# Score stacks filled straight from the product parts, in a two-layer attention and recurrence kernel

### What is the reference?

```python
# layer 0, per batch; C = 128 channels, T = 256 positions
q = layer_norm(transpose(x + pos)); kv = layer_norm(transpose(ctx + pos))
Q, K, V = split(q @ Wq), split(kv @ Wk), split(kv @ Wv)          # 16 heads of 8
ctx = softmax(Q @ K.T / sqrt(8)) @ V
r = ctx @ Wo + q
x = r + gelu(layer_norm(r) @ W1 + b1) @ W2 + b2                  # back to (128, 256)
# layer 1, per batch: 128 steps, 256 channels
xn = layer_norm(x); x5 = xn + shift(xn) * (mix + tanh(...) @ maa_w2)
r, k, v, w, g = projections of x5
s_t = k_t v_t + w_t * s_(t-1);  out_t = r_t (u k_t v_t + s_(t-1))   # a scan over the steps
x = x + (group_norm(out) * g) @ Wo.T
x = x + sigmoid(xr @ Fr.T) * (relu(xk @ Fk.T)**2 @ Fv.T)
```

### Which lines change?

There are now three pairs of stacks in SBUF and no DRAM tensor for them. Each of the twelve transfers of a batch writes its part straight into its rows of a stack, every eighth partition. The wait for free stacks moves to these transfers and looks three batches back instead of two. The columns in which the maxima are kept are reordered, so that one guard row of all heads goes with one transfer, two transfers per batch instead of four. The zero fills of the Q stacks move from POOL to DVE, ahead of DVE's own fills, three in number; POOL fills three K stacks. Both tables of places are new throughout; two lines of each are shown.

```diff
-SCORE_ROWS = PRODUCTS * D0
+ROW_STEP = 8
 BEGIN = {
-    "a": (0, 516, 1450, 2311, 3056, 3784, 4503, 5224),
-    "g": (1541, 2452, 3232, 3965, 4632, 5355, 6096, 6856),
+    "a": (0, 775, 1694, 2612, 3307, 4048, 4781, 5504),
+    "g": (2764, 3761, 4542, 5282, 6010, 6741, 7563, 8294),
...
 AT = {
     "a": {
-        "SP": {"load": 0, "spill": (530, 598, 956), "stack": 1021},
-        "PE": {"centre": 615, "var": 686, "spread": 756, "qk": 788, "v": 815},
+        "SP": {"load": 0, "spill": (1811, 2125, 2361)},
+        "PE": {"centre": 1680, "var": 1756, "spread": 1796, "qk": 1818, "v": 1901},
...
-        q_stack = two("q_stack", [128, H0 // 2, T], BF16)
-        k_stack = two("k_stack", [128, H0 // 2, T], BF16)
+        q_stack = [sb(f"q_stack{n}", [128, H0 // 2, T], BF16) for n in range(3)]
+        k_stack = [sb(f"k_stack{n}", [128, H0 // 2, T], BF16) for n in range(3)]
...
-        stacks = nc.dram_tensor("stacks", (2, 2, 2 * D0, PRODUCTS, H0 // 2, T), BF16, kind="Internal").ap()
...
                     if a := due(at, "SP", "spill", part):
+                        if a.n == 0:
+                            sp.wait_ge(s_setup, SETUP)
+                        if a.n >= 3:
+                            sp.wait_ge(s_score_t, (a.n - 2) * H0)
                         sp.wait_ge((s_high, s_middle, s_parts)[part], a.n + 1)
-                        for side, which in enumerate((Q_ROWS, K_ROWS)):
+                        for side, (dst, which) in enumerate(((q_stack, Q_ROWS), (k_stack, K_ROWS))):
                             for row in range(PRODUCTS)[which[part]]:
-                                sp.dma_start(stacks[a.p, side, :, row], parts[:, part, side, :]).then_inc(s_spilled[a.p], 16)
-                if a := due(at, "SP", "stack"):
-                    if a.n == 0:
-                        sp.wait_ge(s_setup, SETUP)
-                    if a.n >= 2:
-                        sp.wait_ge(s_score_t, (a.n - 1) * H0)
-                    sp.wait_ge(s_spilled[a.p], dma(a, 12))
-                    for side, dst in enumerate((q_stack, k_stack)):
-                        for e in range(2):
-                            sp.dma_start(dst[a.p][64 * e:64 * e + SCORE_ROWS, :, :],
-                                         stacks[a.p, side, e * D0:(e + 1) * D0].rearrange("d r i t -> (d r) i t")).then_inc(s_stacked[a.p], 16)
+                                sp.dma_start(dst[a.ring][row:128:ROW_STEP, :, :], parts[:, part, side, :]).then_inc(s_stacked[a.p], 16)
                 if g := due(at, "SP", "guard"):
                     sp.wait_ge(s_guard_c, g.n + 1)
                     for part in range(2):
-                        for e in range(2):
-                            row = 64 * e + TOP_ROWS + part
-                            sp.dma_start(q_stack[g.p][row:row + 1, :, :], guard[e:H0:2, part, :]
-                                         ).then_inc(s_guard_in[g.p], 16)
+                        sp.dma_start(q_stack[g.ring][TOP_ROWS + part:128:64, :, :], guard[:, part, :]).then_inc(s_guard_in[g.p], 16)
...
-                            pe.wait_ge(s_stacked[g.p], dma(g, 4))
+                            pe.wait_ge(s_stacked[g.p], dma(g, 12))
...
-                        act.wait_ge(s_spilled[1 - a.p], dma(BATCHES[a.n - 1], 12))
+                        act.wait_ge(s_stacked[1 - a.p], dma(BATCHES[a.n - 1], 12))
...
+            for n in range(3):
+                pool.memset(k_stack[n][:, :, :], 1.0).then_inc(s_setup, 1)
             for p in range(2):
-                pool.memset(k_stack[p][:, :, :], 1.0).then_inc(s_setup, 1)
-                pool.memset(q_stack[p][:, :, :], 0.0).then_inc(s_setup, 1)
...
         def _(dve):
+            for n in range(3):
+                dve.memset(q_stack[n][:, :, :], 0.0).then_inc(s_setup, 1)
             for p in range(3):
                 dve.memset(v_pad[p][:, :, :, :], 0.0).then_inc(s_pads, 1)
...
-                        dve.tensor_reduce(top[:, :, head], a_score[head % 2][:, :].rearrange("p (a t) -> p a t", a=2), AX.X, ALU.max
+                        dve.tensor_reduce(top[:, :, H0 // 2 * (head % 2) + head // 2], a_score[head % 2][:, :].rearrange("p (a t) -> p a t", a=2), AX.X, ALU.max
```

More of the change, by code:

```diff
@@ L64 @@
     "a": {
-        "SP": {"load": 0, "spill": (530, 598, 956), "stack": 1021},
-        "PE": {"centre": 615, "var": 686, "spread": 756, "qk": 788, "v": 815},
-        "ACT": {"dev": 608, "affine": 706, "high": 723, "v_pad": 766, "middle": 1051},
-        "POOL": {"zsum": 588, "rstd_a": 1069},
-        "DVE": {"var_a": 682, "nrm": 726, "left": 834, "parts": 1072},
+        "SP": {"load": 0, "spill": (1811, 2125, 2361)},
+        "PE": {"centre": 1680, "var": 1756, "spread": 1796, "qk": 1818, "v": 1901},
@@ L70 @@
+        "ACT": {"dev": 1778, "affine": 1840, "high": 1857, "v_pad": 1948, "middle": 2151},
+        "POOL": {"zsum": 1497, "rstd_a": 1749},
+        "DVE": {"var_a": 1755, "nrm": 1791, "left": 1898, "parts": 2191},
     },
     "g": {
-        "SP": {"guard": 12},
-        "PE": {"top": (0, 7, 44, 44, 133, 150, 201, 228, 266, 295, 305, 324, 342, 364, 373, 385), "guard": 411},
-        "DVE": {"top": (3, 8, 83, 86, 130, 153, 202, 271, 282, 282, 317, 325, 349, 373, 383, 385), "guard": 408},
+        "SP": {"guard": 385},
@@ L75 @@
+        "PE": {"top": (0, 10, 49, 102, 153, 154, 204, 230, 261, 262, 284, 295, 328, 353, 375, 382), "guard": 428},
+        "DVE": {"top": (53, 59, 119, 128, 157, 166, 206, 227, 247, 256, 283, 317, 341, 342, 360, 379), "guard": 439},
     },
     "r": {
-        "SP": {"values": 0, "v_rep": (0, 117)},
[3 rows of a table removed]
-        "DVE": {"norm1": 109, "xh1": 151, "sx1": 201, "mix": (354, 367, 389), "mixed": 403, "ruk": 667, "gate": 1032, "scan": (685, 755),
-            "rst_high": 790},
+        "SP": {"values": 0, "v_rep": (196, 229)},
[3 rows of a table added]
@@ L83 @@
+        "DVE": {"norm1": 35, "xh1": 108, "sx1": 223, "mix": (280, 291, 293), "mixed": 306, "ruk": 609, "gate": 452, "scan": (601, 705),
+            "rst_high": 717},
     },
     "o": {
[L85 to L89, removed]
+        "SP": {"store": 1996},
@@ L90 @@
+        "PE": {"bonus": 0, "read": (26, 38), "turn_read": 59, "turn_att": 307, "o_wo": 346, "turn2": 434, "ff_in": 580, "ff_out": 637},
+        "ACT": {"read": 26, "ag": 278, "xt2": 456, "kk": 630},
+        "POOL": {"hrs": 233, "rstd2": 436},
+        "DVE": {"heads": 130, "attn": 271, "agg": 308, "x2": 355, "xh2": 379, "xkr": 435, "y": 630, "yo": 673},
     },
     "h": {
-        "PE": {"scores": (0, 38, 91, 91, 106, 126, 150, 163, 201, 268, 311, 342, 344, 352, 388, 400), "sums": (131, 343, 417, 425), "turn_sums": 455,
-            "turn_ctx": 498, "wo": 509, "h_centre": 562, "h_var": 567, "h_spread": 628, "ffn1": 696, "ffn2": 716},
@@ L94 @@
[L94 to L97, removed]
+        "PE": {"scores": (0, 7, 108, 108, 114, 163, 189, 215, 233, 254, 305, 306, 334, 344, 363, 385), "sums": (143, 333, 393, 441),
+            "turn_sums": 475, "turn_ctx": 496, "wo": 516, "h_centre": 547, "h_var": 604, "h_spread": 662, "ffn1": 696, "ffn2": 729},
@@ L98 @@
+        "ACT": {"probs": (34, 47, 151, 154, 172, 183, 184, 214, 234, 242, 254, 260, 279, 332, 366, 471), "sums": 476, "ctxn": 540, "h_dev": 624,
+            "fn": 715, "to_gelu": 671, "gelu": 737, "to_exp": 759},
+        "POOL": {"rstd_h": 572},
+        "DVE": {"ctxq": 464, "res": 538, "var_h": 587, "nrm_h": 652, "x1": 731},
     },
@@ L276, in build @@
         s_const, s_weights, s_initial, s_zero, s_setup, s_pads = (sem(n) for n in ("s_const", "s_weights", "s_initial", "s_zero", "s_setup", "s_pads"))
-        s_x_in, s_spilled, s_stacked, s_guard_in, s_v_out, s_stored = (
-            two_sems(n) for n in ("s_x_in", "s_spilled", "s_stacked", "s_guard_in", "s_v_out", "s_stored"))
+        s_x_in, s_stacked, s_guard_in, s_v_out, s_stored = (
+            two_sems(n) for n in ("s_x_in", "s_stacked", "s_guard_in", "s_v_out", "s_stored"))
         (s_zsum, s_centred, s_dev, s_var, s_vareps, s_rstd, s_spread, s_nrm, s_qkvn, s_qk, s_v, s_high, s_left, s_middle, s_parts,
@@ L440, in _ @@
                             mm = pe.matmul(a_score[head % 2][:, j * T:(j + 1) * T],
-                                           q_stack[g.p][e:e + TOP_ROWS, head // 2, j * 128:(j + 1) * 128],
-                                           k_stack[g.p][e:e + TOP_ROWS, head // 2, :], start=True, stop=True)
+                                           q_stack[g.ring][e:e + TOP_ROWS, head // 2, j * 128:(j + 1) * 128],
+                                           k_stack[g.ring][e:e + TOP_ROWS, head // 2, :], start=True, stop=True)
                         mm.then_inc(s_scored, 1)
@@ L453, in _ @@
                         if turn == 0:
-                            pe.wait_ge(s_guard_in[h.p], dma(h, 4))
+                            pe.wait_ge(s_guard_in[h.p], dma(h, 2))
                             if h.n >= 1:
@@ L461, in _ @@
                             mm = pe.matmul(h_score[head % 2][:, j * T:(j + 1) * T],
```

(8 more changed lines are left out.)

### What does the profiler show before the change?

How to read it: one execution, slowest core, us unless ns; L and a number is a source line. 1 busy time by engine, 2 the same in 40 slices (tenths; PEclk the granted TensorE clock), 3 DMA queues, 4 the chain that set the end, 5 groups by cost and what they waited for, 6 DMA issues and landing times.

```text
span 470.3 us, 6548 instructions
## 1 busy us (share of the span) xinstructions
PE 351.7 (75%) x2400; PEld 226.7 (48%) x2400; DVE 289.3 (62%) x623; ACT 215.5 (46%) x473; POOL 144.7 (31%) x103
## 2 busy tenths in 40 slices
PE   1557677878888988898888888878987887574224
PEld 0442242645655665557555745564564555363013
DVE  3016438167498847983898399758876636475521
ACT  0231045484475457635763675375447546123010
POOL 7100101101525071507050704155042433507220
PEclk9998569799998989997999899989989997688555
DMA  8335312221441421134114310430030040004000
GB/s 259 129 83 125 85 29 63 68 58 33 103 100 46 100 71 46 46 93 100 34 47 99 94 35 23 102 92 1 25 89 1 2 111 1 0 18 105 1 1 11
DMA packets 25969, 29.76 MB, mean 63 GB/s; under 512 B 4304, under 2 KB 22096, under 8 KB 25808
## 3 DMA queue, kind: packets, MB, share of 16 engines
q1 hardware_dynamic: 25792, 25.86, 22.3%
q10 hardware_dynamic: 144, 3.47, 1.9%
HBM read 20.80 MB, written 8.39 MB: 62 GB/s over the span
## 4 chain that ended last, share of the span: by engine, by line
PE 40%; DVE 28%; issue 13%; ACT 11%; POOL 4%; SPq 1%; DMA 0%; POOLq 0%; ACTq 0%; DVEq 0%
DVE top L839 6%; PE o_bank L388 5%; PE h_sum L473 4%; DVE mixed L904 3%; DVE st L935 3%; PE r_one L381 3%; PE r_two L528 2%; PE r_two L381 2%; PE a_odd L417 2%; PE r_one L394 2%; PE o_bank L381 2%; PE a_odd L440 2%; DVE st L939 2%; ACT probs L654 1%; SPq L334 1%
## 5 line engine op out<-in xcount | busy, mean ns | idle before, releaser
L802 POOL TENSOR_TENSOR hrs<-hvar,mhalf 128x32 f32<-128x32 f32 x8 | 43.7, 5466 | 34.9 <-DVE hvar L958 34.9
L839 DVE TENSOR_REDUCE top<-a_even 128x2 f32<-128x512 f32 x64 | 43.9, 687 | 12.1 <-PE a_even L440 8.1
L654 ACT ACTIVATE probs<-h_even 128x512 f32<-128x512 f32 x64 | 38.3, 598 | 22.9 <-PE h_even L461 17.3
L839 DVE TENSOR_REDUCE top<-a_odd 128x2 f32<-128x512 f32 x64 | 43.8, 685 | 6.0 <-PE a_odd L440 4.0
L935 DVE TENSOR_TENSOR_SCAN st<-dec_rep,v_rep 128x1024 f32<-128x1024 f32 x16 | 39.8, 2486 | 6.5 <-POOL v_rep L795 5.6
L795 POOL TENSOR_TENSOR v_rep<-v_rep,rk 128x1016 f32<-128x1016 f32 x16 | 39.4, 2462 | 0.0
L654 ACT ACTIVATE probs<-h_odd 128x512 f32<-128x512 f32 x64 | 38.4, 599 | 2.0 <-PE h_odd L461 1.7
L473 PE MATMUL h_sum<-probs,v_pad 128*32 128x256 f32 x512 | 34.1, 385 | 0.1
L440 PE MATMUL a_even<-k_stack,q_stack 62*128 62x256 bf16 x128 | 26.2, 287 | 8.4 <-DVE top L839 6.3
L440 PE MATMUL a_odd<-k_stack,q_stack 62*128 62x256 bf16 x128 | 26.4, 288 | 5.1 <-DVE top L839 4.7
L461 PE MATMUL h_even<-q_stack,k_stack 64*128 64x256 bf16 x128 | 25.1, 277 | 4.4 <-ACT probs L654 4.0
(11 more groups left out here) (160 smaller groups left out, 820.2 us busy)
## 6 DMA issues: line engine op xcount, KB each, us to landing
v_rep<-values SPq DMA_DIRECT2D x16, 511.5 KB, 5.4
stacks<-parts SPq DMA_DIRECT2D x96, 64.0 KB, 2.1
W<-in_weights ACTq DMA_DIRECT2D x1, 3392.0 KB, 11.0
q_stack<-stacks SPq DMA_DIRECT2D x16, 192.0 KB, 3.3
k_stack<-stacks SPq DMA_DIRECT2D x16, 192.0 KB, 4.2
xin<-in_x SPq DMA_DIRECT2D x8, 128.0 KB, 2.4
xin<-in_ctx SPq DMA_DIRECT2D x8, 128.0 KB, 2.2
values<-vt SPq DMA_DIRECT2D x8, 128.0 KB, 1.8
```

The source lines that it names most:

```text
L654: act.activation(flat(probs[turn % PROBS][:, :, :]), h_score[HEAD_ORDER[turn] % 2][:, :], ACT.Exp, scale=SCORE_SCALE).then_inc(s_probs, 1)
L802: pool.tensor_tensor(hrs[:, :], hvar[:, :], mhalf[:, :], ALU.pow).then_inc(s_hrs, 1)
L839: dve.tensor_reduce(top[:, :, head], a_score[head % 2][:, :].rearrange("p (a t) -> p a t", a=2), AX.X, ALU.max).then_inc(s_top, 1)
```

### What were the times without the change?

| what | value |
|---|---|
| time, median of 2 runs | 470.57 us (470.04 to 471.1) |
| the profiled execution: its own time, its span | 472.1 us, 470.3 us |
| busy PE, DVE, ACT, POOL | 351.7, 289.3, 215.5, 144.7 us |
| granted TensorE clock, mean | 0.879 |
| parts to DRAM | 96 transfers of 64 KB, 2.1 us from issue to landing |
| DRAM to Q stack, to K stack | 16 and 16 transfers of 192 KB, 3.3 and 4.2 us |
| guard rows into the Q stack | 32 transfers of 4 KB |
| chain of work that ended last, by engine | PE 40%, DVE 28%, issue 13%, ACT 11%, POOL 4%, SP queue 1%, DMA 0% |

### What did the forecast say?

The prediction took TensorE's busy time to bound the batches in the middle of the run. It summed 1 (transfers) + 1.3 (fills) + 2.8 (order), about 5 us off 470.6 us, and predicted 465.5 us, between 456 and 474.

### What happened to the run time?

The changed kernel takes 456.63 us (median of 11 runs, 451.87 to 458.98); the kernel before, run beside it, takes 473.04 us (10 runs). The ratio is 0.97 with a 95% interval of 0.9655 to 0.9746: about 14 us faster. The ratios here are taken over the fast executions alone, so they differ from those of the medians (0.965 here).

A forecast was written before the change was run, and what follows sets the result against it.

The forecast's parts named there:

- faster by over 2%: Whole kernel: the case that the change makes it faster by over 2%, given a chance of 0.27.
- the likeliest case, within 2%: Whole kernel: the case that the time stays within 2% of the kernel before, given a chance of 0.66.
- The way through DRAM is hardly on the path: Stack transfers: removing the DRAM stop and the wait two batches back saves 1 us; stack transfers end 1.7 us of idle time.
- The fills at the head: Setup: fills split between POOL and DVE let ScalarE start at about 10.6 instead of 11.86 us; 1.3 us, at most 1.7.
- The new order, 2.8 us: Three mid-run batches: reordering recovers about a sixth of TensorE's 16.7 us idle time, said to be mostly DVE pacing the maxima.
- the sentence at the head of the forecast: Mid-run batches: TensorE sets the pace, so rearranging the same matmuls takes at most 5 to 6 us from a batch.
- The slower side: New places put matmuls ahead of ready ones: DVE's 41.7 us grow by a quarter, 481 us; slower by over 2%, 0.07.

### Why the prediction held, and where its sum was off

The forecast was 465.5 us, within 456 and 474 us, with faster by over 2% at 0.27; measured were 456.63 us against 473.04 us, a ratio of 0.97. The direction was right. The range held by 0.63 us, at its lower edge, and owes that to its width: the likeliest case, within 2%, did not come, and the sum was a third of what came, 5 us against some 14 to 16 us.

The main cause of the measured outcome is the new order of the engines' streams. With the new order and the fills, but the product rows still through DRAM, the kernel took 458.96 us, a ratio of 0.9652, against 0.97 of the whole change. With the transfers and fills alone it took 469.72 us, a ratio of 0.9942. The order hangs together: with only the last two pairs of score matmuls of the guard stage, their maxima and the guard put back ahead of the recurrence's matmuls, the changed kernel took 477.51 us. Which piece of the new order carries how much of the gain is not shown.

Point by point:

- *The way through DRAM is hardly on the path, 1 us.* Right within the noise. The transfers and fills alone brought 2.7 us, of which 1.7 us are the fills; the order with the DRAM stop kept had all of the gain by the ratios, and all but 2.3 us by the medians. One thing was not in the sum: a wait in SyncE's stream also holds what stands behind it. With the reads from DRAM placed just ahead of an output store, DVE waited 3.4 us for that store and the kernel took 465.64 us; with the reads behind it, and the fills on DVE, 458.96 us. That the store's wait and the fills (3.4 + 1.7 us) make most of those 6.7 us is not shown: the two profiled executions, 461.64 and 460.13 us, are only 1.5 us apart.
- *The fills at the head, 1.3 us and at most 1.7 us.* The mechanism was right: 1.73 us. The term was a little small because I took DVE's fill to last as long as POOL's, 1.80 us; it took 0.91 us, as 1024 elements of four bytes, so DVE's own fills did not become the limit. The Trainium skill, VectorE: DVE Perf Modes, section "Zero memsets can be issued as uint32 (trn2)", says that a fill with zero of two-byte elements can go as half as many four-byte ones; the trace agrees, with 128x1024 uint32 in 0.91 us.
- *The new order, 2.8 us, a sixth of TensorE's idle time over three batches.* This is the step that failed: the whole change less the 2.7 us that the transfers and fills bring leaves some 11 us for the order. It failed in an odd way: idle time in those three batches did fall by 2.9 us, but their length fell by 14.0 us. That the idle time came out as forecast is luck, for the reason given, that it is mostly DVE pacing the maxima, is not what the trace shows: of the 16.7 us the maxima ended 2.7 us, results of ScalarE 10.9 us. The larger error is the sentence at the head of the forecast, that no rearrangement of the same matmuls can take more than TensorE's idle time from a batch. It treats busy time as fixed. TensorE's busy time fell by 11.2 us, from 122.70 to 111.53 us, with the same matmuls. The granted clock of 0.93, 0.93 and 0.96 stood in the same rows: by it, some 6.7, 6.5 and 3.6 us (an estimate: twice the missing share of each length) ran at half the clock, and I read past it.
- *The slower side: matmuls of one batch ahead of others that are ready, 481 us.* The mechanism is real, but the change did not bring it: put into the new order, with the last two pairs of score matmuls ahead of sixteen matmuls that were ready, it gave 477.51 us. Its price was a quarter of the 41.7 us of idle time that the maxima end, but only 11.0 us of these were idle time of the matmuls, the rest of the weight loads. In the new order the 41.7 and 11.0 us became 28.3 and 6.4 us.

What the clock alone is worth is not settled; two estimates bound it. By the clock column some 16.8 us of the three batches (6.7 + 6.5 + 3.6) ran at half the clock before, and none do now. Matmuls that took 2.06 us there take 1.14 us at the full clock, so of the 14.0 us about 8.4 us, half of that time, can at most be the clock, and some 5.6 us or more are the order in other ways. The other estimate comes from one stretch of two kernels with the new order: from the first score matmul of stage h to the first maa matmul, the same 228 matmuls took 36.32 us at a clock of 0.91 (new places alone) and 39.43 us at 0.79 (with the fills on DVE and the reads moved). That is 3.1 us for some 10 us more at half the clock; by this rate the 16.8 us are worth some 5 us.

Work added to the old order in the gap ahead of the clock's fall does not settle it. Two batches of the profiled execution kept the full clock and took 44.06 and 44.38 us, 1.50 us of added work in each, against 46.70 and 45.10 us without and 42.12 and 41.11 us in the new order. But that kernel took 473.04 us against 473.0 us: no gain. In the profiled execution what the later batches gained, 5.9 us, was lost ahead of them, 4.4 us before any added matmul had run. The same work added to the new order made it 461.25 us against 456.63 us.

Open as well is the 2.9 us that the new order loses from the last batch's first maa matmul to the end. It belongs to the new places, for it is there with the product rows still through DRAM (66.66 us, against 63.60 us in the kernel before and 66.46 us in the changed one); the waits behind it were not traced.

### What carries over to other kernels?

Where engines run fixed streams, matmuls that each wait for another engine can stand among matmuls that need nothing from it; undoing that for two pairs per batch cost some 20 us of 457 in this kernel. Busy time of TensorE is no lower bound while the clock column is under 1.00: look for the stretch where it is 0.50, and at what TensorE did just before. A transfer's latency can be off the path and the wait for it still harmful, through what stands behind it in the same queue's stream; and a change that also reorders the streams has to be split in two before the gain is put down to the part in its title.

### What did the runs show of the hardware?

- In the kernel before, the clock fell to 0.50 after 3.00 us in which TensorE was busy 2.10 us and no wait between matmuls was longer than 0.90 us, and stayed there for 6.6 us though TensorE was busy 6.17 us of them. With the old places it fell in the same part of nearly every batch, in both kernels that have them without added work. A longer single wait need not bring a fall: further on in the same batch TensorE waited 1.04 us for ScalarE (until 226.94 us), and in the changed kernel as long (until 218.33 us), and the clock stayed at 1.00.
- A fall can cost nothing: from 37 to 64 us the clock was 0.60 in the kernel before and 1.00 in the run with the new places alone, where the same operations stand. DVE's maxima and a chain of waits set the pace there, and from the first score matmul of the guard stage to the first of stage h it was 26.8 us (39.3 to 66.1 us) and 27.1 us (39.6 to 66.7 us). In the stretch behind it a fall did cost: the same 228 matmuls, in two runs with the new places, took 36.32 us at 0.91 and 39.43 us at 0.79, TensorE busy 29.75 and 32.57 us of them.
- A direct transfer of 64 KB from the parts to every eighth partition of a stack landed in 2.0 us by the median, as one to DRAM did in 2.1 us.
